# Key and value weights streamed from DRAM, and own-engine waits for every hazard, in an attention-plus-FFN layer

## The edit

Two things are changed. In `Pipe.add` only TensorE's waits on its own earlier steps are still left out; ScalarE and VectorE now wait for their own earlier reads and writes of a resource too (write after read, write after write), where before they waited on themselves only for read after write. And the transposed key and value weights are no longer kept in SBUF: they go through `dstage` to DRAM, and each slice reads them again through the `wst` ring, four tiles of 512 KB for K and four for V. The K and V projections therefore loop over the contraction outside and over four heads (or four token blocks) inside, adding into the four banks of `p_out`; the normalisation of the four heads, and the four copies of V, come after all products.

```diff
 
         def dep(d, kind):
             for sm, (pe, pv) in d.items():
-                if pe == eng:
-                    if kind == "raw":
-                        if eng == "tensor":
-                            continue
-                    else:
-                        if eng in self.COMPUTE:
-                            continue
+                if pe == eng and eng == "tensor":
+                    continue
                 waits[sm] = max(waits.get(sm, 0), pv)
 
         for r in reads:
...
     wqT_s = nc.dram_tensor("wqT_s", [16 * 128, 2048], BF16, kind="Internal").ap()
     wguT_s = nc.dram_tensor("wguT_s", [128 * 128, 2048], BF16, kind="Internal").ap()
     woT_s = nc.dram_tensor("woT_s", [4 * 16 * 128, 512], BF16, kind="Internal").ap()
+    wkT_s = nc.dram_tensor("wkT_s", [16 * 128, 512], BF16, kind="Internal").ap()
+    wvT_s = nc.dram_tensor("wvT_s", [16 * 128, 512], BF16, kind="Internal").ap()
     wpT_s = nc.dram_tensor("wpT_s", [4 * 64 * 128, 512], BF16, kind="Internal").ap()
 
     ident_np = np.eye(128, dtype=BF)
...
         eps_ln = sb("eps_ln", [128, 1], F32)
         eps_qk = sb("eps_qk", [128, 1], F32)
         eps_ff = sb("eps_ff", [128, 1], F32)
-        wkT_sb = sb("wkT_sb", [128, 8192], BF16)
-        wvT_sb = sb("wvT_sb", [128, 8192], BF16)
 
         CONST = "consts"
         pp.add("sync", lambda e: e.dma_start(out=ident_sb[:], in_=ident_d),
...
                                 reads=["dstage"], writes=[dstres],
                                 group="g_" + dstres)
 
-            def kmap(i, r=None):
-                if i == "stride":
-                    return 128
-                return i * 2048 + (r * 8) * 128
-
-            def vmap(i, r=None):
-                if i == "stride":
-                    return 512
-                return (r * 8) * 512 + i * 128
-
-            wclass(wk_d, 4, 2048, False, "sbuf", dst_sb=wkT_sb, dst_pitch=8192,
-                   colmap=kmap, sbres="wkTsb")
-            wclass(wv_d, 4, 2048, False, "sbuf", dst_sb=wvT_sb, dst_pitch=8192,
-                   colmap=vmap, sbres="wvTsb")
+            wclass(wk_d, 4, 2048, False, "dsgroup", dst=wkT_s, dstres="wkTs")
+            wclass(wv_d, 4, 2048, False, "dsgroup", dst=wvT_s, dstres="wvTs")
             wclass(wq_d, 16, 2048, False, "panel", dst=wqT_s, dstres="wqTs")
             wclass(wgu_d, 128, 2048, True, "panel", dst=wguT_s, dstres="wguTs")
             wclass(wo_d, 16, 2048, False, "dsgroup", dst=woT_s, dstres="woTs")
...
 
             if maxphase < 2:
                 continue
+            for c4 in range(4):
+                wr = next_wst()
+                pp.add("sync", (lambda c4=c4, wr=wr: lambda e: e.dma_start(
+                    out=wst_sb[wr][:].rearrange("p (b c) -> p b c", c=512),
+                    in_=wkT_s[c4 * 512:(c4 + 1) * 512, :].rearrange(
+                        "(b p) c -> p b c", p=128)))(),
+                    reads=["wkTs"], writes=[f"wst{wr}"], group=f"g_wst{wr}")
+                for dcl in range(4):
+                    dc = c4 * 4 + dcl
+
+                    def kmm(e, dc=dc, dcl=dcl, wr=wr):
+                        for kvc in range(KV):
+                            ins = e.matmul(
+                                p_out[:, kvc * 512:(kvc + 1) * 512],
+                                wst_sb[wr][:, dcl * 512 + kvc * 128:
+                                           dcl * 512 + (kvc + 1) * 128],
+                                xnT_sb[:, dc * 512:(dc + 1) * 512],
+                                start=(dc == 0), stop=(dc == DC - 1))
+                        return ins
+                    pp.add("tensor", kmm, reads=[f"wst{wr}", "xnT"],
+                           writes=["pO0", "pO1", "pO2", "pO3"])
             for kvc in range(KV):
-                def kproj(e, kvc=kvc):
-                    for dc in range(DC):
-                        ins = e.matmul(pA[:],
-                                       wkT_sb[:, kvc * 2048 + dc * 128:
-                                              kvc * 2048 + (dc + 1) * 128],
-                                       xnT_sb[:, dc * 512:(dc + 1) * 512],
-                                       start=(dc == 0), stop=(dc == DC - 1))
-                    return ins
-                pp.add("tensor", kproj, reads=["wkTsb", "xnT"], writes=["pA"])
-                pp.add("scalar", lambda e: e.activation(sqs_sb[:], pA[:],
-                                                        AF.Square),
-                       reads=["pA"], writes=["sqs"])
+                pp.add("scalar", (lambda kvc=kvc: lambda e: e.activation(
+                    sqs_sb[:], p_out[:, kvc * 512:(kvc + 1) * 512], AF.Square))(),
+                    reads=[f"pO{kvc}"], writes=["sqs"])
                 pp.add("tensor", lambda e: e.matmul(pB[:], ones_sb[:], sqs_sb[:],
                                                     start=True, stop=True),
                        reads=["sqs", CONST], writes=["pB"])
...
                 pp.add("vector", (lambda kvc=kvc, tok0=tok0: lambda e:
                                   e.scalar_tensor_tensor(
                     knT_sb[:, kvc * 2048 + tok0:kvc * 2048 + tok0 + TS],
-                    pA[:], gk_sb[:], rkb_sb[:], ALU.mult, ALU.mult))(),
-                    reads=["pA", "rkb", CONST], writes=[f"knT{s}"])
+                    p_out[:, kvc * 512:(kvc + 1) * 512],
+                    gk_sb[:], rkb_sb[:], ALU.mult, ALU.mult))(),
+                    reads=[f"pO{kvc}", "rkb", CONST], writes=[f"knT{s}"])
+            for c4 in range(4):
+                wr = next_wst()
+                pp.add("sync", (lambda c4=c4, wr=wr: lambda e: e.dma_start(
+                    out=wst_sb[wr][:].rearrange("p (b c) -> p b c", c=512),
+                    in_=wvT_s[c4 * 512:(c4 + 1) * 512, :].rearrange(
+                        "(b p) c -> p b c", p=128)))(),
+                    reads=["wvTs"], writes=[f"wst{wr}"], group=f"g_wst{wr}")
+                for dcl in range(4):
+                    dc = c4 * 4 + dcl
+
+                    def vmm(e, dc=dc, dcl=dcl, wr=wr):
+                        for t in range(TQ):
+                            ins = e.matmul(
+                                p_out[:, t * 512:(t + 1) * 512],
+                                xnT_sb[:, dc * 512 + t * 128:
+                                       dc * 512 + (t + 1) * 128],
+                                wst_sb[wr][:, dcl * 512:(dcl + 1) * 512],
+                                start=(dc == 0), stop=(dc == DC - 1))
+                        return ins
+                    pp.add("tensor", vmm, reads=[f"wst{wr}", "xnT"],
+                           writes=["pO0", "pO1", "pO2", "pO3"])
             for t in range(TQ):
-                def vproj(e, t=t):
-                    for dc in range(DC):
-                        ins = e.matmul(pC[:],
-                                       xnT_sb[:, dc * 512 + t * 128:
-                                              dc * 512 + (t + 1) * 128],
-                                       wvT_sb[:, dc * 512:(dc + 1) * 512],
-                                       start=(dc == 0), stop=(dc == DC - 1))
-                    return ins
-                pp.add("tensor", vproj, reads=["xnT", "wvTsb"], writes=["pC"])
                 pp.add("vector", (lambda s=s, t=t: lambda e: e.tensor_copy(
-                    v_sb[:, (s * TQ + t) * 512:(s * TQ + t + 1) * 512], pC[:]))(),
-                    reads=["pC"], writes=[f"v{s}"])
+                    v_sb[:, (s * TQ + t) * 512:(s * TQ + t + 1) * 512],
+                    p_out[:, t * 512:(t + 1) * 512]))(),
+                    reads=[f"pO{t}"], writes=[f"v{s}"])
 
             if maxphase < 3:
                 continue
```

More of the change, by code:

```diff
@@ L371, in build @@
                     ("wguT0", lambda: wguT_s[0:128, :], [128, 2048], "wguTs"),
-                    ("wkT", lambda: wkT_sb[:], [128, 8192], "wkTsb"),
-                    ("wvT", lambda: wvT_sb[:], [128, 8192], "wvTsb"),
                     ("wpT0", lambda: wpT_s[0:128, :], [128, 512], "wpTs"),
```

## What the kernel has to compute

```python
xn = _layernorm(x)
# attention
q = rmsnorm((xn @ wq.T), q_gamma)          # 16 heads of 128
k = rmsnorm((xn @ wk.T), k_gamma)          # 4 heads of 128
v = xn @ wv.T                              # 4 heads of 128
attn = softmax(where(causal, -inf, 50 * tanh(q @ k.T * SCALE / 50)))
a = (attn @ v) @ wo.T
# FFN; every weight group of 64 becomes {-1, 0, 1} * mean(|w|)
gate, up = split(xn @ ternary(w_gate_up).T)     # 8192 each
f = rms_norm(silu(gate) * up) @ ternary(w_proj).T
out = x + a + f
```

## The kernel as it stood

| what | value |
|---|---|
| time, 2 runs | 9914.83 and 10263.54 us, median 10089.18 us |
| profiled execution | time 9660.45 us, span 9658.6 us on the slowest core |
| TensorE (PE) busy | 4890.8 us, 51% |
| VectorE (DVE) busy | 3210.1 us, 33% |
| ScalarE (ACT) busy | 2467.2 us, 26% |
| DMA | 747.42 MB, mean 77 GB/s |

### Its profile

The page is one execution under the profiler, slowest core; times in us unless marked ns, Lnnn a source line. Parts: engine busy times, 40 slices in busy tenths (PEclk is TensorE's granted clock), DMA queues, the critical chain, the costliest instruction groups (busy, mean ns, idle before and its releaser), DMA issues.

```text
span 9658.6 us, 73865 instructions; the slowest of 8 cores (9623.3 to 9658.6 us)
## 1 busy us (share of the span) xinstructions
PE 4890.8 (51%) x24416; PEld 2466.2 (26%) x24416; DVE 3210.1 (33%) x4343; ACT 2467.2 (26%) x3794; POOL 165.9 (2%) x316
## 2 busy tenths in 40 slices
PE   2111111111115378875458886544788844457888
PEld 2111111000002133332223332222333322333333
DVE  3777774455443410003440001344100034441000
ACT  3444543233321311101331100144111013441110
POOL 0000000000000000000000000000000000000000
PEclk6555555555557599987559997755899965558999
DMA  6333334222220033340003333100233410002334
GB/s 127 94 95 94 94 94 98 68 64 61 63 68 29 7 105 118 118 148 24 11 19 121 118 127 105 35 1 1 92 118 116 143 40 16 1 1 96 118 118 133
DMA packets 360788, 747.42 MB, mean 77 GB/s; under 512 B 27360, under 2 KB 232416, under 8 KB 358368
## 3 DMA queue, kind: packets, MB, share of 16 engines
q1 hardware_dynamic: 319584, 587.49, 17.8%
q0 software_dynamic: 40832, 155.21, 8.4%
HBM read 730.01 MB, written 134.22 MB: 89 GB/s over the span
## 4 chain that ended last, share of the span: by engine, by line
PE 42%; DVE 13%; ACT 8%; issue 6%; DMA 1%; DVEq 0%; ACTq 0%; POOLq 0%; POOL 0%
PE p_out L909 10%; PE pB L842 9%; PE pA L830 9%; PE pA L536 3%; ACT big_sb L679 3%; DVE mst_sb L663 3%; PE pT L721 3%; PE p_out L789 2%; DVE rkb_sb L564 2%; DVE big_sb L848 2%; ACT hsq L852 2%; DVE big_sb L727 1%; DMA out<-outb 1%; ACT big_sb L646 1%; PE pC L856 1%
## 5 line engine op out<-in xcount | busy, mean ns | idle before, releaser
L300 PE MATMUL pW<-ident_sb,what 128*128 128x128 bf16 x3072 | 358.0, 309 | 2176.0 <-DVE what L267 2176.0
L909 PE MATMUL p_out<-wst,big_sb 128*128 128x512 bf16 x4096 | 918.4, 388 | 110.2 <-DVE outb L921 110.2
L842 PE MATMUL pB<-xnT_sb,wst 128*128 128x512 bf16 x4096 | 925.8, 379 | 0.0
L830 PE MATMUL pA<-xnT_sb,wst 128*128 128x512 bf16 x4096 | 925.2, 379 | 0.0
L300 PEld LDWEIGHTS pW<-ident_sb,what 128*128 128x128 bf16 x3072 | 312.4, 143 | 2221.6 <-issue 2221.6
L848 DVE TENSOR_TENSOR big_sb<-As,pB 128x512 bf16<-128x512 f32 x256 | 176.0, 688 | 2101.1 <-PE pB L842 2101.1
L261 DVE TENSOR_TENSOR u_t<-aw_t,th_f 128x2048 bf16<-128x2048 bf16 x192 | 440.1, 2292 | 714.5 <-ACT aw_t L241 714.3
L679 ACT ACTIVATE big_sb<-big_sb,mst_sb 128x512 bf16<-128x512 f32 (+3 forms) x640 | 415.5, 649 | 970.4 <-DVE mst_sb L666 970.4
L909 PEld LDWEIGHTS p_out<-wst,big_sb 128*128 128x128 bf16 x4096 | 407.9, 100 | 619.6 <-issue 158.2
L247 DVE TENSOR_REDUCE gsum<-wnat 128x32 f32<-128x2048 bf16 x192 | 437.6, 2279 | 282.4 <-DMA wnat<-wp 154.3
L842 PEld LDWEIGHTS pB<-xnT_sb,wst 128*128 128x128 bf16 x4096 | 400.8, 98 | 483.2
(11 more groups left out here) (91 smaller groups left out, 5076.9 us busy)
## 6 DMA issues: line engine op xcount, KB each, us to landing
wst<-wguT_s SPq DMA_DIRECT2D x512, 512.0 KB, 3.2
wst<-wpT_s SPq DMA_DIRECT2D x256, 512.0 KB, 3.7
wnat<-wgu POOLq DMA_DIRECT2D x128, 512.0 KB, 5.1
wguT_s<-pstage SPq DMA_DIRECT2D x128, 512.0 KB, 2.6
wnat<-wp POOLq DMA_DIRECT2D x64, 512.0 KB, 5.1
wpT_s<-dstage SPq DMA_DIRECT2D x256, 128.0 KB, 1.7
wst<-wqT_s SPq DMA_DIRECT2D x64, 512.0 KB, 3.2
wst<-woT_s SPq DMA_DIRECT2D x64, 512.0 KB, 3.7
```

The lines of the kernel that those rows point to most:

```text
L300: ins = e.transpose(pW[pwp][:, b * 128:(b + 1) * 128], srcT[:, blk * 128:(blk + 1) * 128], ident_sb[:])
L830: ins = e.matmul(pA[:], wst_sb[wr1][:, dc * 128:(dc + 1) * 128], xnT_sb[:, dc * 512:(dc + 1) * 512], start=(dc == 0), stop=(dc == DC - 1))
L842: ins = e.matmul(pB[:], wst_sb[wr2][:, dc * 128:(dc + 1) * 128], xnT_sb[:, dc * 512:(dc + 1) * 512], start=(dc == 0), stop=(dc == DC - 1))
L909: ins = e.matmul(p_out[:, t * 512:(t + 1) * 512], big_sb[:, hc * 512 + t * 128: hc * 512 + (t + 1) * 128], wst_sb[wr][:, (hc % 4) * 512:(h ...
```

## Expected

The prediction took chains between engines, not one engine, as the bound where the change acts. Its terms, 38 + 77 + 8 + 30 - 20 = +133 us on 10089 us, gave about 10220 us, range 9780 to 10390 us.

## On the chip

Run time went up by 2.4%.

The kernel took 10126.57 us (median of 13 runs, 9877.23 to 10461.23) beside 9956.96 us of the kernel before (10 runs, 9655.74 to 10263.54). The ratio is 1.0236, 95% interval 1.0211 to 1.026: slower by 2.4%. Executions in which a die (four of the eight cores) ran at a lower clock are left out of the ratios, and one experiment that had only such executions at first was run a second time.

What follows compares the result with a forecast made beforehand.

Steps and rivals of the forecast that it cites:

- Links on ScalarE: Weight stage and attention: each wait for ScalarE's own preceding step costs about 0.20 us, 192 times (+38 us) and 384 times (+77 us).
- The hyperbolic tangents: Attention: their new waits on ScalarE's own steps mostly hide behind TensorE, adding 8 us.
- On VectorE nearly all dependent steps waited before: VectorE: nearly all its dependent steps already waited on its own earlier writes; no term in the sum.
- The staging tile at the start: Weight stage: the value weights' first copies wait until the key weights have left the staging tile, about 30 us once.
- The K and V projections, forecast -20 us: Projections: 62.9 us of waits for VectorE go, but four normalisations in a row return most, about -20 us.
- a way to a kernel that isn't slower: Projections: unbroken key products take 395 ns, not 537, worth 36 us; with own-engine waits hidden, 10063 us; no separate chance.

## Review

### Why the prediction was right in its main mechanism and short in its size

The main cause of the loss is the new rule by which ScalarE and VectorE wait for their own earlier steps: with that rule alone, and the two weights left in SBUF, the kernel took 1.0213 of the time before; with the two weights streamed and the old rule for nearly all waits it took 0.9988. The forecast was 1.3% slower, with most weight on a change within 2%; it came out at 2.4%. The direction, the cause and the largest terms were right.

The forecast's sum was 133 us, and the profiles show 217. The 84 us between them are the Q projections (+43), FFN up (+20) and FFN down (+6), which the sum had at nothing; the start of the weight stage, priced at half (+30); attention, above all its tangents (+14); the rest of the weight stage (+2); and, the other way, the K and V projections (-26) and the layer norm and output projection (-5). That the forecast time, 10220 us, lies within 1% of the measured 10126.57 us is in part luck: it started from 10089 us, the median of two executions, which is 132 us above the median of the ten (9956.96 us), and added too small a loss.

- **Links on ScalarE, forecast 38 us in the weight stage and 77 us among attention's exponentials: right.** In the prediction a link, a step's wait for the step just ahead on its own engine, was worth 0.20 us, the difference between a start 0.10 us before the other's end and 0.10 us after it. The exponentials went from 0.72 and 0.71 us apart to 0.91 us, and with 384 such links that is about 73 us; the copies of a gate/up tile went from 1.93 to 2.17 us for two, and 128 x 0.24 = 31 us is what the gate/up tiles lost. With these links (and the tangents') alone taken out of the changed kernel, attention fell from 1942.1 to 1846.8 us and the weight stage from 2954.2 to 2917.3 us.
- **The hyperbolic tangents, forecast 8 us: too small.** They were said to hide behind TensorE. In the fourth slice they don't: TensorE's fourth score product waits for the second tangent, and the transposes of the pair before stand behind that product in TensorE's order. They start 0.25 us later after the first tangent (1.81 against 1.56 us), and 64 x 0.25 = 16 us. With 64 x 3 x 0.19 = 37 us of the exponentials that makes 53 of the 58 us by which attention grew in that slice.
- **"On VectorE nearly all dependent steps waited before": the step that failed.** By this the prediction took VectorE's new waits for free. But the rule also gives VectorE waits on steps of its own that ended microseconds ago, and the prediction counted only waits that find something still running. A fulfilled wait costs about 0.07 us too, where it stands behind the wait that blocks, and the scheduler sorts the waits of a step by name, so that VectorE's own comes last. In FFN up TensorE's last product releases a weight load on SyncE's queue and VectorE's product alike. Timeline of the kernel before:

```profile
3707.99 0.32 SPq L818 DMA_DIRECT2D wst<-wguT_s  x1
3708.02 0.69 DVE L848 TENSOR_TENSOR big_sb<-As,pB 128x512 bf16<-128x512 f32 x1 [8.53 <-PE pB L842]
```

Timeline of the kernel after:

```profile
3703.33 0.32 SPq L825 DMA_DIRECT2D wst<-wguT_s  x1
3703.43 0.69 DVE L855 TENSOR_TENSOR big_sb<-As,pB 128x512 bf16<-128x512 f32 x1 [8.32 <-PE pB L849]
```

And the same with an engine's own wait put first:

```profile
3703.47 0.32 SPq L826 DMA_DIRECT2D wst<-wguT_s  x1
3703.50 0.69 DVE L856 TENSOR_TENSOR big_sb<-As,pB 128x512 bf16<-128x512 f32 x1 [8.26 <-PE pB L850]
```

VectorE starts 0.10 us behind the load after the change, and 0.03 us behind it before the change and with its own wait first. The median over FFN up went from 0.02 to 0.09 us. The step is on the path 256 times: 256 x 0.07 = 18 of FFN up's +20.4 us, and with the other order, and as many instructions, FFN up took 2319.9 us again. On ScalarE the same kind of wait costs little here. Its name comes ahead of TensorE's and VectorE's, so the wait is over while the engine is idle anyway; with the links alone taken out and all these waits left in, attention was within 4 us of before (1846.8 and 1843.2 us).

- **The Q projections, not in the forecast's sum: +42.7 us, out of two waits of 0.07 us a head.** Between a head's products and the next head's, VectorE and TensorE hand work to each other; from VectorE's scaling to the next head's first weight load the mean went from 7.02 to 7.09 us, the one added wait. But the products themselves, up to VectorE's scaling, went from 5.74 to 6.33 us, of which another added wait is 0.07. Over 64 heads the two waits are 9 us. The other 34 us are products at TensorE's lower clock, 1.2 of 2.4 GHz (a product takes 0.63 us there, and 0.38 at the higher), of which there are more. Windows over the Q projections of the first slice of the kernel before (us; busy us of PE, PEld, DVE, ACT, POOL, granted clock, DMA share, GB/s):

```profile
2976.50:3180.50 204.00, 106.65 (x338) 46.24 (x336) 71.76 (x93) 20.59 (x32) 0.00 (x0) 0.73 0.12 41
```

The same stretch of the kernel after:

```profile
3062.00:3276.70 214.70, 114.97 (x337) 48.18 (x336) 73.84 (x96) 20.55 (x32) 0.00 (x0) 0.66 0.12 42
```

The same stretch with an engine's own wait put first:

```profile
3089.60:3293.40 203.80, 106.48 (x337) 46.12 (x336) 73.84 (x96) 20.55 (x32) 0.00 (x0) 0.72 0.14 44
```

The granted clock is 0.66 after the change, 0.73 before it and 0.72 with the own wait first. In the kernel before, TensorE's time for a head's 16 products ran through a cycle of some five heads (4.54, 5.42, 5.86, 6.08, 6.20 us, and again 4.57); after the change it climbs to 6.18 us and stays there. Nothing but the order of the waits separates 859.3 from 820.0 us, and with the weights streamed and the old waits the Q projections took 816.4 us, so neither the weight ring nor the K and V projections ahead did it.

- **The staging tile at the start, forecast 30 us: half of the 60 us.** The value copies' wait for the key weights' stores was foreseen, and measured 41.79 us. That the query tiles' stores then stand behind the value weights' sixteen in one queue was not, and cost another wait of 33.09 us. With the weights streamed and the old waits the weight stage took 2913.4 us, 59 us over before. The sixteen stores of a group hold the queue for 40.15 and 46.87 us because each waits until the one ahead has landed. Whether names of their own would shorten this was not tried.
- **The K and V projections, forecast -20 us: right in sign, -46.1 us measured, and for another reason.** The forecast had 62.9 us of TensorE's waits going, most of them to return, since the four normalisations now stand in a row. They returned all: TensorE's gaps between the heads' products were 77.9 us in the four slices, and those between K and V are 77.9 us now. The gain has three other parts. The unbroken K products took 66.1 us and not 91.8 (426 and not 537 ns each), which the prediction had put down as a way to a kernel that isn't slower; the four groups of V products no longer wait for one another's copies (17.1 us); and 4.4 us between K and V before are part of the row now. The V products took 1.2 us more.

The Trainium skill, "VectorE: DVE Perf Modes", section "The DRAIN you can't avoid", reports eight copies on VectorE that took the same time with a semaphore after each as with one after the last, and says that the semaphore costs nothing extra. No run here repeats those copies; for the operations that the traces do show, the measurement decides, and there a wait was not free. The three tiny memsets at the start of the program stood 0.03 us apart on VectorE before (21.84, 21.87, 21.90) and 0.20 and 0.19 us with the new rule (21.88, 22.08, 22.27), and on ScalarE, of which the page does not speak there, a pair of copies went from 1.93 to 2.17 us. Timeline of VectorE, the kernel before and the kernel after:

```profile
21.84 0.06 DVE L207 MEMSET eps_ln<- 128x1 f32 x1 [21.84 <-DMA gk_sb<-kg]
21.87 0.06 DVE L208 MEMSET eps_qk<- 128x1 f32 x1
```

```profile
21.88 0.06 DVE L202 MEMSET eps_ln<- 128x1 f32 x1 [21.88 <-DMA gk_sb<-kg]
22.08 0.06 DVE L203 MEMSET eps_qk<- 128x1 f32 x1
```

The Trainium skill, "Perfetto Trace Analysis", section "Identifying Dependency Chains", says that a step that waits on several engines may have wait instructions put ahead of it; the 2312 added waits, each an instruction of its own, with as many computing ones as before, agree.

What is left open: why a gap of a tenth of a microsecond in 13 us ends the cycle of the clock. The runs show only that it does. FFN down's 6 us come with the new waits (1092.1 us with the new rule alone, 1084.0 before), but neither the other order (1091.9) nor taking the links out (1092.5) gave them back, so which waits make them is open too.

### What to carry to other kernels

A rule for waits is priced step by step along the path, by two numbers from the trace: the start-to-start time of neighbours with and without a wait between them (here 0.20 to 0.24 us), and the cost of a wait that is already fulfilled but stands behind the one that blocks (here 0.07 us). Give columns that different steps write names of their own, and put the wait that will come last at the end of the list: taking the waits among ScalarE's neighbours away cut the loss from 2.4% to 0.8%, and changing the order alone to 1.9%. Look at TensorE's clock too: in the Q projections, where TensorE waits in every round and runs partly at its lower clock, 0.14 us of delay became 0.67 us a head; in FFN up, at a granted clock of 0.99 to 1.00, 0.07 us stayed 0.07 us. And when waits are gathered in one place, add up the whole chain there: the four normalisations in a row cost TensorE the 77.9 us that it had waited between the heads.

### What the runs showed of the hardware

A wait that was fulfilled long before still cost 0.07 us when it was looked at after the blocking one, on VectorE behind TensorE and, with the order turned, behind VectorE itself. In a loop of heads of 12.8 us, 0.07 us more in each of two places lowered TensorE's granted clock from 0.73 to 0.66 in that stretch and made a head 0.67 us longer. A store of 128 KB from the staging tile landed after a median of 1.7 us; with each waiting for the one ahead, sixteen of them held one queue for 40.15 us (key weights) and 46.87 us (value weights), and copies with a staging tile of their own waited 33.09 us behind the latter.
